# A vision tower with causal attention: output and feed-forward products over two weight panels at once, and products in halves between the attention steps

## The chip, the cores and the metric

One Trainium2 chip; the program runs on 8 cores, each with 4 of the 32 images. The metric is the device time of the slowest core in microseconds (us). Times, spans and clocks are of one profiled execution unless a median is named.

## The reference

```python
h = token_kernel(log_dt, Lambda, x, 1024)          # 32 images, 128 tokens, 1024 wide
h = concatenate([cls_tok, h], axis=1)              # 129 tokens
h = h + attention(layernorm(h))                    # 32 heads of 32, 8 key heads, causal, rotary
h = h + layernorm(h) @ (sum_k alphas_k * bases_k).T
```

`token_kernel` is the real part of a sum over 64 exponentials per token. The attention's selection of chunks leaves every causal position in at this length, so it is plain causal softmax. Everything is float32.

## The kernel before

**Precision.** A product of two float32 operands is made from three matmuls: each operand is split into a high part (float32r) and a low part (the rest), and high x high, low x high, high x low are summed in PSUM (`three`, L1314 to L1320). The activations' parts are `th` and `tl` (`ch`, `cl` for the class token). The weights come in 14 panels of 1024 x 256: 0 values, 1 keys, 2 to 5 queries, 6 to 9 output, 10 to 13 feed-forward. A panel is loaded into one of two staging buffers (SyncE, L1001 on), ScalarE copies its high part ("split", L1111), VectorE (panels to 8, L1237) or POOL (9 to 13, four instructions, L1053) subtracts for the low part ("low"). There are four places for split panels and a fifth, `after_queries`, that is free once the last scores are made. SyncE loads panel n into its buffer when the low part of panel n - 2 is done.

**Order.** After a prelude (tokens, feed-forward weights, norms of the first rows) every engine walks the same list `SEQ` of steps, made by `schedule` (L758), and does its own share of each step, in order; semaphores join them. Attention is 8 units (4 images times 2 halves of the heads) in four quarters each. For unit u TensorE makes the scores (L1412), VectorE masks them and takes the row extreme (L1260, L1264, a quarter each, "sc"), ScalarE exponentiates ("ex"), TensorE transposes ("t", L1423, one PSUM bank `pT`, copied out by ScalarE, L1151), multiplies with the values ("pv", L1440), and the rows are divided: VectorE makes reciprocals ("on", L1272), POOL spreads them ("rb", L1080), TensorE turns them ("a", L1431), ScalarE copies them to `ob` ("ac", L1121), VectorE multiplies ("am", L1276), ScalarE and VectorE split the result into `th`, `tl` ("al" L1128, "tl" L1248). The steps of different units overlap: quarter j of round u holds scores of unit u, transposes of u - 1, values of u - 2.

**Fill.** The table `fill` (written by hand) puts other items into the quarters: value, key and query products, output products o(panel, image, half) of 12 matmuls, class-token output products `oc` on sums of a panel that POOL makes ("sums", L1069: three additions), statistics and norms of finished rows ("ms", "m", with POOL's rstd, L1043), and their transposes `y` (copied high by ScalarE, L1115; low by VectorE, L1251). Behind attention come the rest of the output products, the feed-forward products f(panel, image) of 24 matmuls and one for the class token, fc. An item is evicted by VectorE (o and f: L1303, added to `x`), and SyncE stores each f piece.

**Banks.** `banks_of` (L835) hands out PSUM banks to the items by turns: two (`pI`) from the first value product to the last "pv", four outside. An item waits until the one before it in its bank is taken (L1336).

```python
s += [("f", 0, 0), ("m", 3), ("split", 12), ("f", 0, 1), ("low", 12), ("f", 0, 2), ("y", 3, 0), ("split", 13), ("f", 1, 0), ("y", 3, 1)]
s += [("f", 1, 1), ("low", 13), ("fc",), ("f", 0, 3), ("f", 1, 2), ("f", 1, 3)]
```

## Time and profile before

| | us |
|---|---|
| median of 3 runs | 319.14 (318.44 to 319.16) |
| profiled execution: span of the slowest core | 317.7 |
| spans of all eight cores | 312.5 to 317.7 |
| busy, slowest core: TensorE / VectorE / ScalarE / POOL | 264.6 / 206.6 / 163.5 / 153.3 |

The profiled execution's own time is its span, 317.7 us from the first to the last instruction; what lies around it shows as 1.4 us to the median. A matmul's busy time is longer than the step from one to the next, since they are pipelined; steps are read from the start times. The prelude ends near 86 us, attention runs from about 136 to 254 us, and the last products end at 315 us.

### The profile page before, as it was taken

The numbers are of one execution on the slowest core, as the hardware profiler recorded it, in microseconds if no ns is written. First come the engines' busy times: TensorE is split into PE (matmuls) and PEld (weight loads), VectorE is DVE, ScalarE is ACT, GpSimd is POOL, SyncE is SP. The second block draws the span as 40 slices with busy tenths as digits, with TensorE's granted clock in tenths as the row PEclk, the third lists the DMA queues.
The fourth block names the chain that finished last, engine by engine and source line by source line (L and its number), as shares of the span: only waits on it lengthen the run. The fifth ranks groups of instructions, "written<-read, shape, count | busy, mean of one in ns | idle before, by whom it ended". The sixth has DMA issues, their size and how long they took to land.

```text
span 317.7 us, 7669 instructions; the slowest of 8 cores (312.5 to 317.7 us)
## 1 busy us (share of the span) xinstructions
PE 264.6 (83%) x3084; PEld 238.5 (75%) x3084; DVE 206.6 (65%) x373; ACT 163.5 (51%) x446; POOL 153.3 (48%) x127
## 2 busy tenths in 40 slices
PE   0076539766599999999998599999999989999996
PEld 0076528666499988997876378877887879999996
DVE  0999978799845744376949977896897654321111
ACT  2799906288606040047868768877987624200000
POOL 3478989999810475831596672100010437660000
PEclk9998556799789999999999979999999999999999
DMA  5938988774572572303123124000000030511111
GB/s 111 375 133 290 358 270 267 219 246 124 129 244 88 144 274 112 134 0 110 37 120 134 33 100 135 2 2 0 3 3 0 2 132 2 182 38 50 35 50 52
DMA packets 17203, 37.66 MB, mean 119 GB/s; under 512 B 9840, under 2 KB 12432, under 8 KB 13840
## 3 DMA queue, kind: packets, MB, share of 16 engines
q1 hardware_dynamic: 15872, 28.76, 28.5%
q0 software_dynamic: 1152, 8.39, 7.4%
q8 instruction: 25, 0.41, 0.5%
q14 instruction: 10, 0.08, 0.1%
q10 hardware_dynamic: 144, 0.02, 0.0%
HBM read 24.57 MB, written 8.40 MB: 104 GB/s over the span
## 4 chain that ended last, share of the span: by engine, by line
PE 65%; DVE 10%; POOL 9%; ACT 6%; issue 5%; DMA 5%; DVEq 0%; ACTq 0%; POOLq 0%
PE pI L1318 35%; PE pS L1318 16%; PE pT L1423 4%; PE pS L1412 2%; PE pO L1440 2%; DMA logdt<-in_log_dt 2%; POOL work L416 2%; POOL after_queries L1053 2%; DMA wfs<-x_tok 2%; POOL C L385 2%; ACT pr L1139 1%; PE pI L1352 1%; POOL work L417 1%; DMA x_tok<-xk 1%; PE pW L718 1%
## 5 line engine op out<-in xcount | busy, mean ns | idle before, releaser
L1139 ACT ACTIVATE pr<-pr,top 128x128 f32<-128x128 f32 x128 | 49.5, 394 | 22.9 <-DVE top L1264 22.9
L1318 PE MATMUL pI<-w,th 128*128 128x256 f32 x208 | 39.2, 288 | 1.3 <-DVE x L1303 1.2
L698 PE MATMUL pW<-pick,base 128*128 128x32 bf16 x768 | 21.1, 184 | 22.4 <-POOL pick L367 17.6
L698 PEld LDWEIGHTS pW<-pick,base 128*128 128x128 bf16 x768 | 20.5, 102 | 22.9 <-POOL pick L367 17.7
L1303 DVE TENSOR_TENSOR x<-pI,x 128x256 f32<-128x256 f32 x37 | 15.5, 420 | 31.5 <-PE pI L1318 31.5
L718 PE MATMUL pW<-work 128*64 128x64 f32 x512 | 21.2, 243 | 16.4 <-DVE work L680 8.4
L1318 PEld LDWEIGHTS pI<-w,th 128*128 128x128 f32 x208 | 32.3, 191 | 2.5 <-DVE x L1303 1.5
L718 PEld LDWEIGHTS pW<-work 128*64 128x64 f32 x512 | 19.1, 155 | 18.1 <-issue 14.9
L1091 POOL TENSOR_TENSOR rs<-rs,rope 128x512 f32<-128x512 f32 x9 | 15.5, 1721 | 31.1 <-DVE rs L1205 19.2
L1318 PE MATMUL pI<-w,tl 128*128 128x256 f32 x104 | 29.4, 282 | 0.0
L1318 PE MATMUL pI<-wh,th 128*128 128x256 f32 x96 | 28.9, 301 | 0.0
L1151 ACT ACTIVATE pt<-pT 128x512 f32<-128x512 f32 x32 | 18.9, 591 | 19.1 <-PE pT L1423 15.9
L1318 PE MATMUL pI<-wl,th 128*128 128x256 f32 x96 | 27.7, 288 | 0.0
L1318 PE MATMUL pI<-wh,tl 128*128 128x256 f32 x96 | 27.6, 288 | 0.0
L1080 POOL COPY last_tokens<-rec 128x512 f32<-128x512 f32 x8 | 6.8, 854 | 37.2 <-DVE rec L1272 37.2
L1139 ACT ACTIVATION_READ_ACCUMULATOR pr<-pr,top 128x1 f32 x128 | 24.7, 193 | 0.0
L1264 DVE TENSOR_REDUCE top<-pr 128x4 f32<-128x516 f32 x32 | 22.1, 691 | 1.1
L1260 DVE TENSOR_TENSOR pr<-pS,mask 128x512 f32<-128x512 f32 x32 | 21.5, 672 | 2.0 <-PE pS L1412 2.0
L1423 PE MATMUL pT<-ident,pr 128*128 128x128 f32 x128 | 19.7, 276 | 2.9 <-ACT pt L1151 2.7
L1318 PEld LDWEIGHTS pI<-wh,th 128*128 128x128 f32 x96 | 18.9, 197 | 3.7 <-issue 3.7
L1318 PE MATMUL pI<-th,w 128*128 128x512 f32 x64 | 20.8, 396 | 0.0
L1318 PEld LDWEIGHTS pI<-w,tl 128*128 128x128 f32 x104 | 19.9, 191 | 0.0
(245 smaller groups left out, 776.3 us busy)
## 6 DMA issues: line engine op xcount, KB each, us to landing
stage<-in_panels SPq DMA_DIRECT2D x10, 1024.0 KB, 6.2
base<-in_bases POOLq DMA_DIRECT2D x8, 1024.0 KB, 9.6
wf<-wfs SPq DMA_DIRECT2D x4, 1024.0 KB, 6.7
stage<-wf SPq DMA_DIRECT2D x4, 1024.0 KB, 4.9
x<-x_tok SPq DMA_DIRECT2D x4, 512.0 KB, 9.9
out_tokens<-x SPq DMA_DIRECT2D x16, 128.0 KB, 1.8
x_tok<-xk SPq DMA_DIRECT2D x10, 128.0 KB, 4.0
wfs<-x_tok SPq DMA_DIRECT2D x2, 512.0 KB, 4.3
```

The lines of the kernel that those rows point to most:

```text
L385: G_.tensor_tensor(t[:], t[:], mpart("C"), ALU.mult).then_inc(scaled, 1)
L698: last = nc.tensor.matmul(pW[n % 2 if n < LATE else 1][:, i, OB * b:OB * (b + 1)], base[n % NBASE][:, b, P * i:P * (i + 1)], pick[:, NPART ...
L718: last = nc.tensor.matmul(pK[i % 2][64 * r:64 * r + NB * NA, q * NBT:(q + 1) * NBT], G[u][:, h * NB * NA:(h + 1) * NB * NA], b[u][:, h * N ...
L1080: nc.gpsimd.tensor_copy(recb.rearrange("p (m j d) -> p m j d", m=4, j=4), rec[u % 2][:].rearrange("p (j m) -> p m j", m=4).unsqueeze(3) .b ...
L1091: nc.gpsimd.tensor_tensor(both(rs[r % 2][:]), both(rs[r % 2][:]), sin, ALU.mult).then_inc(sin_done, 1)
L1139: last = nc.scalar.activation(v, v, ACT.Exp, scale=-1.0, bias=top[par][:, 4 * j + m:4 * j + m + 1], accum_out=sums[par][:, 4 * j + m:4 * j ...
L1151: nc.scalar.activation(pt[j][:], pT[:], ACT.Copy).then_inc(pt_copied, 1)
L1260: V_.tensor_tensor(v, four(pS[j]), mask[:].unsqueeze(1).broadcast_to([P, 4, T]), ALU.add).then_inc(masked, 1)
L1264: V_.tensor_reduce(tops(top[par], j), with_zero(pr[par], j), AX.X, ALU.min).then_inc(top_ready, 1)
L1303: V_.tensor_tensor(res, bank[:, 0:PW], res, ALU.add).then_inc(item_taken, 1)
L1318: last = nc.tensor.matmul(out, lhs(a, i), rhs(b, i), start=(i == blocks.start and k == 0), stop=(i == blocks.stop - 1 and k == 2))
L1423: last = nc.tensor.transpose(pT[:, m * T:(m + 1) * T], pr[u % 2][:, c:c + T], ident[:])
```

## The change

The output panels are read two at a time: panels of a pair lie in two neighbouring places (`w01`, `w23`) and one matmul streams 256 columns of each, 512 in all. Feed-forward panels 11 and 12 are joined likewise; 10 and 13 stay alone. The host swaps the last two output panels in the order of loading (`O_COLUMNS`), so that they lie right. In attention, query and output products are cut into two halves of the contraction, ("part", step) and step, which stand in different quarters; a part opens the bank and the item closes it. Several splits, low parts and sums stand in other quarters, and the low part of panel 11 is made by VectorE.

```diff
             dve.wait_ge(mem["split_high"], 1)
-            V.tensor_tensor(mem["w1"][:, 1].rearrange("p i n -> p (i n)"), mem["stage"][1][:],
-                            mem["w1"][:, 0].rearrange("p i n -> p (i n)").bitcast(F32),
+            V.tensor_tensor(mem["w01"][:, 1, 1].rearrange("p i n -> p (i n)"), mem["stage"][1][:],
+                            mem["w01"][:, 1, 0].rearrange("p i n -> p (i n)").bitcast(F32),
                             ALU.subtract).then_inc(key_low, 1)
...
 CLS = NB
-VECTOR_SPLITS = range(F_PANEL - 1)
+VECTOR_SPLITS = (*range(F_PANEL - 1), F_PANEL + 1)
...
     y = lambda tile: [("y", tile, 0), ("y", tile, 1)]
-    o = lambda b, half, *panels: [("o", p, b, half) for p in panels]
+    o = lambda b, half, pair: [("o", pair, b, half)]
+    part = lambda step: [("part", step[0])]
+    q = lambda block: [("q", block)]
     s = [("ns", 2), ("n", 2), ("ns", 3), ("ck",), ("kp", 0), ("n", 3)] + x(2) + [("kp", 1)] + x(3) + [("split", 2)]
     fill = {
-        (0, 0): [("v", 2), ("sums", 6)], (0, 1): [("v", 3), ("split", 5)], (0, 2): [("low", 5), ("q", 4)],
-        (1, 0): [("split", 6)], (1, 1): [("low", 6), ("q", 5)], (1, 2): [("split", 7), ("sums", 7), ("q", 6)], (1, 3): [("low", 7)],
-        (2, 0): [("oc", 0), ("split", 8)], (2, 1): [("q", 7), ("sums", 8)], (2, 2): [("low", 8), ("split", 9)], (2, 3): [("oc", 1)],
-        (3, 0): o(0, 0, 0) + [("low", 9)], (3, 1): o(0, 0, 1) + [("sums", 9)], (3, 2): [("oc", 2)],
-        (3, 3): o(0, 0, 2),
-        (4, 0): o(1, 0, 0), (4, 1): o(1, 0, 1) + o(0, 0, 3), (4, 2): [("oc", 3)] + o(1, 0, 2) + [("ms", CLS)], (4, 3): o(1, 0, 3) + [("m", CLS)],
-        (5, 0): y(CLS)[:1] + o(2, 0, 0), (5, 1): o(2, 0, 1), (5, 2): y(CLS)[1:] + o(2, 0, 2), (5, 3): o(2, 0, 3),
-        (6, 0): o(0, 1, 0), (6, 1): o(0, 1, 1), (6, 2): o(0, 1, 2), (6, 3): o(0, 1, 3) + [("ms", 0)],
-        (7, 0): o(1, 1, 0) + [("m", 0)], (7, 1): o(1, 1, 1), (7, 2): o(1, 1, 2) + y(0)[:1], (7, 3): o(1, 1, 3) + [("ms", 1)],
-        (8, 0): y(0)[1:] + o(2, 1, 0) + [("m", 1)], (8, 1): o(2, 1, 1) + y(1)[:1],
-        (8, 2): o(2, 1, 2) + y(1)[1:] + [("split", 10), ("low", 10)], (8, 3): o(2, 1, 3) + [("ms", 2)] + o(3, 0, 0),
+        (0, 0): [("v", 2), ("sums", 6)], (0, 1): [("v", 3), ("split", 5)], (0, 2): [("low", 5)] + part(q(4)), (0, 3): q(4),
+        (1, 0): part(q(5)) + [("split", 6)], (1, 1): q(5) + [("low", 6)], (1, 2): part(q(6)) + [("split", 7), ("sums", 7)],
+        (1, 3): q(6) + [("low", 7)],
+        (2, 0): [("oc", 0), ("split", 8)] + part(q(7)), (2, 1): q(7) + [("sums", 8)], (2, 2): [("split", 9)], (2, 3): [("oc", 1)],
+        (3, 0): part(o(0, 0, 0)) + [("low", 8)], (3, 1): o(0, 0, 0) + [("sums", 9), ("low", 9)], (3, 2): [("oc", 2)],
+        (3, 3): part(o(0, 0, 1)),
+        (4, 0): o(0, 0, 1), (4, 1): part(o(1, 0, 0)), (4, 2): o(1, 0, 0) + [("oc", 3), ("ms", CLS)], (4, 3): part(o(1, 0, 1)) + [("m", CLS)],
+        (5, 0): y(CLS)[:1] + o(1, 0, 1), (5, 1): part(o(2, 0, 0)), (5, 2): y(CLS)[1:] + o(2, 0, 0), (5, 3): part(o(2, 0, 1)),
+        (6, 0): o(2, 0, 1), (6, 1): part(o(0, 1, 0)), (6, 2): o(0, 1, 0), (6, 3): o(0, 1, 1) + [("ms", 0)],
+        (7, 0): part(o(1, 1, 0)) + [("m", 0)], (7, 1): o(1, 1, 0), (7, 2): part(o(1, 1, 1)) + y(0)[:1] + [("split", 10), ("low", 10)],
+        (7, 3): o(1, 1, 1) + [("ms", 1)],
+        (8, 0): y(0)[1:] + part(o(2, 1, 0)) + [("m", 1)], (8, 1): o(2, 1, 0) + y(1)[:1],
+        (8, 2): part(o(2, 1, 1)) + y(1)[1:], (8, 3): o(2, 1, 1) + [("ms", 2)],
     }
...
     last = UNITS - 1
-    s += [("pv", last), ("m", 2)] + o(3, 0, 1) + [("am", last), ("al", last)] + o(3, 0, 2) + [("tl", last)]
-    s += y(2)[:1] + o(3, 0, 3) + y(2)[1:]
-    s += o(3, 1, 0) + [("split", 11), ("low", 11)] + o(3, 1, 1) + o(3, 1, 2) + o(3, 1, 3) + [("ms", 3)]
-    s += [("f", 0, 0), ("m", 3), ("split", 12), ("f", 0, 1), ("low", 12), ("f", 0, 2), ("y", 3, 0), ("split", 13), ("f", 1, 0), ("y", 3, 1)]
-    s += [("f", 1, 1), ("low", 13), ("fc",), ("f", 0, 3), ("f", 1, 2), ("f", 1, 3)]
-    s += [("f", p, b) for p in range(2, 4) for b in range(NB)]
+    s += o(3, 0, 0) + [("pv", last), ("m", 2), ("am", last), ("al", last)] + o(3, 0, 1) + [("tl", last)]
+    s += y(2) + o(3, 1, 0) + [("split", 11), ("low", 11)] + o(3, 1, 1) + [("ms", 3), ("split", 12)]
+    s += [("f", 0, 0), ("m", 3), ("low", 12), ("f", 0, 1), ("f", 0, 2), ("y", 3, 0), ("split", 13), ("fc",), ("y", 3, 1)]
+    s += [("f", 0, 3), ("f", 1, 0), ("low", 13)] + [("f", 1, b) for b in range(1, NB)] + [("f", 3, b) for b in range(NB)]
     return s
...
             latest[turn] = step
+            if ("part", step) in seq:
+                assert before[step] is None or seq.index(before[step]) < seq.index(("part", step))
     return bank, before
...
-def panel_of(step):
+def panels_of(step):
     kind = step[0]
-    first = {"cv": V_PANEL, "v": V_PANEL, "ck": K_PANEL, "k": K_PANEL, "q": Q_PANEL, "o": O_PANEL, "f": F_PANEL, "fc": F_PANEL}
-    if kind not in first:
-        return None
-    return first[kind] + (step[1] // 2 if kind == "q" else step[1] if kind in ("o", "f") else 0)
+    if kind in ("cv", "v"):
+        return (V_PANEL,)
+    if kind in ("ck", "k"):
+        return (K_PANEL,)
+    if kind == "q":
+        return (Q_PANEL + step[1] // 2,)
+    if kind == "o":
+        return (O_PANEL + 2 * step[1], O_PANEL + 2 * step[1] + 1)
+    if kind == "f":
+        return {0: (F_PANEL,), 1: (F_PANEL + 1, F_PANEL + 2), 3: (F_PANEL + 3,)}[step[1]]
+    return (F_PANEL,) if kind == "fc" else ()
+O_COLUMNS = (0, 1, 3, 2)
+def columns_of(step):
+    if step[0] == "o":
+        return slice(2 * PW * step[1], 2 * PW * (step[1] + 1))
+    if step[0] == "oc":
+        return slice(PW * O_COLUMNS[step[1]], PW * (O_COLUMNS[step[1]] + 1))
+    return slice(PW * step[1], PW * (step[1] + len(panels_of(step))))
...
         stage, panel_loaded = mem["stage"], mem["panel_loaded"]
-        wh = [mem[f"w{i}"][:, 0] for i in range(2)] + [sb(f"wh{i}", [P, IC, PW], F32R)[:] for i in range(2, RING)]
-        wl = [mem[f"w{i}"][:, 1] for i in range(2)] + [sb(f"wl{i}", [P, IC, PW], F32R)[:] for i in range(2, RING)]
+        w01, w23 = mem["w01"], sb("w23", [P, 2, 2, IC, PW], F32R)
+        wh, wl = ([t[:, i, k] for t in (w01, w23) for i in range(2)] for k in range(2))
         ident, mask = mem["ident"], mem["mask"]
...
                     sp.wait_ge(item_taken, ITEM[step] + 1)
-                    _, p, b = step
-                    sp.dma_start(io["out"][b, :, panel_cols(p)], x[:, b, panel_cols(p)]).then_inc(stored, 16)
+                    b, c = step[2], columns_of(step)
+                    sp.dma_start(io["out"][b, :, c], x[:, b, c]).then_inc(stored, 16)
                     stores += 1
...
-                    dve.wait_ge(item_taken, ITEM[("oc", 3) if tile == CLS else ("o", 3, tile, 1)] + 1)
+                    dve.wait_ge(item_taken, (ITEM["oc", 3] if tile == CLS else LAST_O[tile]) + 1)
                 for h in range(2):
...
                     elif kind in ("o", "f"):
-                        p, b = step[1:3]
-                        res = x[:, b, panel_cols(p)]
+                        c = columns_of(step)
+                        res = x[:, step[2], c]
                         if kind == "o":
                             dve.wait_ge(x_loaded, 16 * NB)
-                        V_.tensor_tensor(res, bank[:, 0:PW], res, ALU.add).then_inc(item_taken, 1)
+                        V_.tensor_tensor(res, bank[:, 0:c.stop - c.start], res, ALU.add).then_inc(item_taken, 1)
                     else:
-                        width = PW if kind == "oc" else P
-                        c0 = PW * step[1] if kind == "oc" else 0
-                        res = xc[0:CW, c0:c0 + width]
-                        V_.tensor_tensor(res, bank[0:CW, 0:width], res, ALU.add).then_inc(item_taken, 1)
+                        c = columns_of(step) if kind == "oc" else slice(0, P)
+                        res = xc[0:CW, c]
+                        V_.tensor_tensor(res, bank[0:CW, 0:c.stop - c.start], res, ALU.add).then_inc(item_taken, 1)
-            def three(out, lhs, rhs, blocks=range(IC)):
+            def three(out, lhs, rhs, blocks=range(IC), whole=None):
+                whole = whole or blocks
                 for i in blocks:
                     for k, (a, b) in enumerate(((0, 0), (0, 1), (1, 0))):
-                        last = nc.tensor.matmul(out, lhs(a, i), rhs(b, i), start=(i == blocks.start and k == 0),
-                                                stop=(i == blocks.stop - 1 and k == 2))
+                        last = nc.tensor.matmul(out, lhs(a, i), rhs(b, i), start=(i == whole.start and k == 0),
+                                                stop=(i == whole.stop - 1 and k == 2))
                 return last
...
-            def item(step):
-                kind, number = step[0], ITEM[step]
-                bank = item_banks[BANK[step]]
+            def weights(step):
+                panels = panels_of(step)
+                if panels[0] == K_PANEL:
+                    pe.wait_ge(mem["key_panel_low"], 1)
+                else:
+                    pe.wait_ge(split_low, panels[-1] + 1)
+                if len(panels) == 1:
+                    return wh[place_of(panels[0])], wl[place_of(panels[0])]
+                t = w01 if 0 in map(place_of, panels) else w23
+                return [t[:, :, k].rearrange("p s i n -> p i s n") for k in range(2)]
+            def open_bank(step):
                     pe.wait_ge(item_taken, ITEM[BEFORE[step]] + 1)
-                panel = panel_of(step)
-                if panel is not None:
-                    if panel == K_PANEL:
-                        pe.wait_ge(mem["key_panel_low"], 1)
-                    else:
-                        pe.wait_ge(split_low, panel + 1)
-                    W = (wh[place_of(panel)], wl[place_of(panel)])
+            def product(step, part=None):
+                kind, bank = step[0], item_banks[BANK[step]]
+                W = weights(step)
+                whole = range(4 * step[3], 4 * step[3] + 4) if kind == "o" else range(IC)
+                middle = (whole.start + whole.stop) // 2
+                blocks = {None: whole, 0: range(whole.start, middle), 1: range(middle, whole.stop)}[part]
+                if kind == "q":
+                    c = P * (step[1] % 2)
+                    return three(bank[:], lambda k, i: W[k][:, i, c:c + P], lambda k, i: X[k][:, i, :], blocks, whole)
+                b = step[2]
+                if kind == "o":
+                    pe.wait_ge(attended, UNIT.index((b, step[3])) + 1)
+                else:
+                    pe.wait_ge(item_taken, ITEM["y", b, 1] + 1)
+                out = bank[:] if len(panels_of(step)) == 2 else bank[:, 0:PW]
+                return three(out, lambda k, i: X[k][:, i, tile_cols(b)], lambda k, i: W[k][:, i], blocks, whole)
+            def item(step):
+                kind = step[0]
+                bank = item_banks[BANK[step]]
+                begun = ("part", step) in SEQ
+                if not begun:
+                    open_bank(step)
+                if kind in ("ck", "cv", "v", "fc"):
+                    W = weights(step)
                 if kind in ("x", "y"):
...
                     last = key_part(step[1], KEY_PARTS[1])
-                elif kind == "q":
-                    c = P * (step[1] % 2)
-                    last = three(bank[:], lambda k, i: W[k][:, i, c:c + P], lambda k, i: X[k][:, i, :])
-                elif kind in ("o", "f"):
-                    b = step[2]
-                    blocks = range(4 * step[3], 4 * step[3] + 4) if kind == "o" else range(IC)
-                    if kind == "o":
-                        pe.wait_ge(attended, UNIT.index((b, step[3])) + 1)
-                    else:
-                        pe.wait_ge(item_taken, ITEM["y", b, 1] + 1)
-                    last = three(bank[:, 0:PW], lambda k, i: X[k][:, i, tile_cols(b)], lambda k, i: W[k][:, i, :], blocks)
+                elif kind in ("q", "o", "f"):
+                    last = product(step, 1 if begun else None)
                 elif kind == "oc":
...
                     item(step)
+                elif kind == "part":
+                    open_bank(step[1])
+                    product(step[1], 0)
                 elif kind == "kp":
...
             mem["mag"] = early.enter_context(nc.sbuf_tensor("mag", [P, 2 * IC * PW], F32))
+            early.enter_context(nc.sbuf_tensor("second_panel_room", [P, 2 * IC * PW], F32))
             mem["base"] = [early.enter_context(nc.sbuf_tensor(f"base{i}", [P, IC * ROWS], BF16)) for i in range(4)]
-        for name, shape in (("w0", [P, 2, IC, PW]), ("th", [P, IC, ROWS]), ("tl", [P, IC, ROWS]), ("w1", [P, 2, IC, PW]),
+        for name, shape in (("w01", [P, 2, 2, IC, PW]), ("th", [P, IC, ROWS]), ("tl", [P, IC, ROWS]),
                             ("ch", [P, IC, CW]), ("cl", [P, IC, CW])):
...
             "cls": lay(turn(f(cls_tok).reshape(D), c, 0)),
-            "panels": lay(np.concatenate([panels(turn(wqkv, c, 0)), panels(turn(wot, c, 1))])),
+            "panels": lay(np.concatenate([panels(turn(wqkv, c, 0)), panels(turn(wot, c, 1))[list(O_COLUMNS)]])),
             "bases": lay(bases.reshape(K, D // OB, OB, D).transpose(0, 2, 1, 3)).reshape(P, D // OB, D),
```

## Rows read from the trace of the kernel before

**Rows 1.** The cores: span and mean granted clock, the slowest one.
```profile
core 3: 317.7 us, clock 0.941
```

**Rows 2.** The page's chain that ended last, by engine.
```profile
PE 65%; DVE 10%; POOL 9%; ACT 6%; issue 5%; DMA 5%; DVEq 0%; ACTq 0%; POOLq 0%
```

**Rows 3.** Two stretches of TensorE: us, busy (instructions), granted clock, DMA share, GB/s.
```profile
178.40:183.00 4.60, 1.68 (x16) 0.95 0.35 85
183.20:186.60 3.40, 3.40 (x22) 0.59 0.40 169
```

**Rows 4.** The chain in order of time: start us, us, what.
```profile
167.95 5.48 PE pI L1318 x24
...
183.41 2.79 PE pI L1318 x12
...
195.21 1.64 PE pI L1318 x12
...
251.48 5.03 POOL after_queries L1053 x4
...
281.81 4.36 PE pS L1318 x48
...
286.17 5.76 PE pI L1318 x48
```

**Rows 5.** TensorE's timeline: start us, us, operation, [idle before, releaser].
```profile
150.87 0.63 PE L1423 MATMUL pT<-ident,pr 128*128 128x128 f32 x4 [0.78 <-ACT pt L1151]
...
181.99 1.42 PE L1440 MATMUL pO<-pt,V 128*32 128x512 f32 x8 [2.30 <-ACT ob L1121]
...
190.86 0.48 PE L1318 MATMUL pI<-w,th 128*128 128x256 f32 x2
...
234.70 0.48 PE L1318 MATMUL pI<-w,th 128*128 128x256 f32 x2
```

**Rows 6.** The waits of TensorE from 190 us on: total us, times, longest.
```profile
PE pI L1352 <- DVE xn L1194: 1.3, 1, 1.3
PE pI L1318 <- DVE x L1303: 1.2, 2, 0.8
PE pI L1352 <- DVE x L1303: 0.5, 1, 0.5
```

**Rows 7.** VectorE: its low parts (ns min/median/max), then its timeline.
```profile
L1237 DVE TENSOR_TENSOR w<-stage,w x3: 2278/2291/3358, 125.8 to 177.1; 128x2048 fp32r<-128x2048 f32 x3
...
180.41 0.74 DVE L1248 SCALAR_TENSOR_TENSOR tl<-ob,vcol,th 128x512 fp32r<-128x512 f32 x1
...
183.44 0.69 DVE L1264 TENSOR_REDUCE top<-pr 128x4 f32<-128x516 f32 x1
...
186.57 0.68 DVE L1276 TENSOR_TENSOR ob<-pO,ob 128x512 f32<-128x512 f32 x1
...
187.37 0.25 DVE L1272 RECIPROCAL rec<-ecls 128x16 f32<-128x16 f32 x1
...
236.40 0.41 DVE L1303 TENSOR_TENSOR x<-pI,x 128x256 f32<-128x256 f32 x1
...
244.72 0.81 DVE L1194 TENSOR_SCALAR xn<-x,mv,rstd 128x1024 f32<-128x1024 f32 x1
...
279.60 0.69 DVE L1251 TENSOR_TENSOR tl<-pI,th 128x512 fp32r<-128x512 f32 x1 [0.64 <-ACT th L1115]
```

**Rows 8.** POOL's timeline in unit 3.
```profile
180.63 5.36 POOL L1053 TENSOR_TENSOR w<-stage,w 128x512 fp32r<-128x512 f32 x4 [2.29 <-DVE w L1237]
...
188.26 1.27 POOL L1069 TENSOR_TENSOR wsum<-stage 128x512 f32<-128x512 f32 x1
...
189.61 2.98 POOL L1069 TENSOR_TENSOR wsum<-wsum,stage 128x512 f32<-128x512 f32 x2
```

**Rows 9.** ScalarE's timeline, around panel 10 and in the last stage.
```profile
249.49 1.91 ACT L1111 ACTIVATE after_queries<-stage 128x2048 fp32r<-128x2048 f32 x1
...
278.97 0.60 ACT L1115 ACTIVATE th<-pI 128x512 fp32r<-128x512 f32 x1 [0.91 <-PE pI L1352]
```

More of the change, by code:

```diff
@@ L421, in _ @@
             pool.wait_ge(key_low, 1)
-            G_.tensor_tensor(mem["w0"][:, 1].rearrange("p i n -> p (i n)"), mem["stage"][0][:],
-                             mem["w0"][:, 0].rearrange("p i n -> p (i n)").bitcast(F32),
+            G_.tensor_tensor(mem["w01"][:, 0, 1].rearrange("p i n -> p (i n)"), mem["stage"][0][:],
+                             mem["w01"][:, 0, 0].rearrange("p i n -> p (i n)").bitcast(F32),
                              ALU.subtract).then_inc(mem["split_low"], 2)
@@ L532, in _ @@
                         act.wait_ge(a2_scaled, A_CUTS)
-                    nc.scalar.activation(mem[f"w{k}"][:, 0].rearrange("p i n -> p (i n)"), mem["stage"][k][:],
+                    nc.scalar.activation(mem["w01"][:, k, 0].rearrange("p i n -> p (i n)"), mem["stage"][k][:],
                                          ACT.Copy).then_inc(mem["split_high"], 1)
@@ L876, in transformer @@
     for step, number in ITEM.items():
-        if panel_of(step) is not None:
-            LAST_USE[panel_of(step)] = number
+        for panel in panels_of(step):
+            LAST_USE[panel] = number
     BANK, BEFORE = banks_of(SEQ)
+    LAST_O = {b: max(number for step, number in ITEM.items() if step[0] == "o" and step[2] == b) for b in range(NB)}
     NORMS = {step: i for i, step in enumerate(s for s in SEQ if s[0] in ("n", "m"))}
@@ L969, in transformer @@
         tile_cols = lambda b: slice(T * b, T * (b + 1))
-        panel_cols = lambda p: slice(PW * p, PW * (p + 1))
         four = lambda bank: bank[:].rearrange("p (i t) -> p i t", i=4)
```

## The prediction

> **What bounds the kernel now.** I read the cores first: the slowest core's span is 317.7 us [rows 1], 1.4 us under the median of the runs shown (319.14), so a sum made on this trace is added to 319.14. A change of about 0.3% (1 us) is what a measurement of this kernel can tell from none. Next the chain of work that ended last: TensorE holds 65% of it, VectorE 10% [rows 2]. In its later two thirds it is nearly all TensorE, so the question is which of its columns get cheaper and where it is made to wait. The chain in order of time prices the products: 24 matmuls of 512 columns take 5.48 us, 228 ns each, and 48 of 256 columns take 5.76 us, 120 ns each [rows 4]. TensorE's own timeline shows where it waits: 0.78 us for a transpose copy in unit 1, 2.30 us for ScalarE's copy ob before the value product of unit 1 [rows 5]; it was busy for 1.68 of 4.60 us there, and behind that the granted clock is 0.59 over a stretch of 3.4 us [rows 3], that is mostly the 1.2 GHz level. After 190 us its waits are few: 1.2 and 0.5 us for evictions, 1.3 us for normed rows [rows 6].
>
> **Width.** The output products become 16 accumulations of 12 matmuls of 512 columns in place of 32 of 12 matmuls of 256; the feed-forward products of panels 11 and 12 do the same over 24 matmuls a tile. That is 192 and 96 pairs, each 2 x 120 - 228 = 12 ns cheaper [rows 4]: 288 x 12 ns = 3.4 us less, all of it on the TensorE path. The right-hand operand now comes from two stretches of 256 columns; the trace has no such operand in a 512-column matmul. Bounds: 0 us gained (if it goes at 240 ns) to 3.4; I take 3.4, since the q products with 512 columns are its nearest row. The Trainium skill, TensorE: Matmul & The Clock Gate, section Back-to-back issue gap, gives an isolated gap of N/2.4 + 2.5 ns. By it a pair would save only 2.5 ns, and the whole would be an estimated 0.7 us in place of 3.4. This case's rows, 120 and 228 ns, do not follow it, so the rows are used. On VectorE 32 evictions of 0.42 us become 16 of about 0.69, off the path and costed at nothing; where one now gates a product it stands below.
>
> **Queries in halves.** Half of q5 now stands between the first two transposes of unit 1, where TensorE waited 0.78 us for the copy [rows 5]; four more restarts of a product behind transposes cost up to 0.2 each (1.64 us for twelve matmuls in place of 1.44 [rows 4]), of which I take 0.08, since part of it is the tail of what is ahead. -0.5 us. Bounds -0.8 to +0.3.
>
> **Low part of panel 8 moved.** Before, VectorE makes it (the one of 3358 ns at 177.1) straight ahead of tl of unit 0 at 180.41 [rows 7], and ScalarE's ob, hence the value product, waits for that tl. Moved behind the first two maskings of unit 3, it lets tl and all after it start 3.3 us sooner and most of the 2.30 us wait goes. What is late next is the low part of panel 9.
>
> **Low part of panel 9 moved, and needed sooner.** This is the term that decides. Before, POOL makes it in unit 3, quarter 0 (180.63, 5.36 us) [rows 8], ahead of the spreading of the reciprocals and of the sums of panel 9. Now it stands behind both in quarter 1. And the product over the second pair of panels, opened in quarter 3, waits for panels 8 and 9 together; before, quarter 3 had panel 8 alone (190.86) [rows 5] and panel 9's piece stood a unit later. POOL's chain: the second masking's reduction ended at 184.13 [rows 7], now at 180.9; low of panel 8 behind it, 2.3 us (the median; 3.36 is the other bound) [rows 7]: 183.2; from the multiplication of ob (186.57) to the end of the reciprocal (187.62) it is 1.05 us [rows 7]: 184.2; from there through the spreading (to 188.26) and the three sums (to 192.59) it is 5.0 us [rows 7, 8]: 189.2; the low part 5.2 us (5.03 in the chain, 5.36 here) [rows 4, 8]: 194.4. So the product starts 3.5 us later than the 190.86 of before, though TensorE would be there at 190.86 - 2.30 - 1.15 (twelve matmuls behind the value product in 2.79 us at the low clock, 1.64 at the full one [rows 4]) = 187.4: it stands still for about 7 us. Nothing covers that: behind the waiting part stand the scores of unit 4, and VectorE and ScalarE have nothing without them. +3.5 us; bounds +2.5 (low of 8 at once in a free VectorE, 5.0 for the rest) to +5.
>
> **Clock behind that hold.** Behind 2.30 us of waiting the trace shows one stretch of 3.4 us at a clock of 0.59 [rows 3], which cost 1.15 us for the 12 matmuls at its head [rows 4]. That loss is already inside the 190.86. After 7 us of idleness I take one such stretch again with a little more work in it: +1.4 us. Bounds 0 to 3.4 (two stretches).
>
> **Two banks.** Inside attention the items take turns on two PSUM banks, and a part opens its bank earlier than the whole piece did. Counting the turns gives three places where the bank was left by the item just before. Unit 5, quarter 1: the part behind o(1,0,1), about 0.35 us. Unit 7, quarter 2: the part of o(1,1,1) wants the bank of o(1,1,0), whose eviction VectorE reaches at 236.40 [rows 7] and which now takes 0.69: free at 237.0, where TensorE is ready at 234.70 [rows 5]: 2.3 us. Unit 8, quarter 2: the part of o(2,1,1) wants the bank of the first y of tile 1, released after a ScalarE copy (0.60) and a VectorE subtraction (0.69) [rows 7, 9], with about 0.4 of transposes beside them: 1.0 us. Together 3.65, against 1.2 + 0.5 of eviction waits that go [rows 6]: +1.95 us. Bounds 0 to +2.5.
>
> **Split and low part of panel 10 moved from unit 8 to unit 7.** The ScalarE copy is 1.91 us [rows 9], now ahead of the copy of the transposes and of ob, where that engine has little to spare; POOL's 5.03 us [rows 4] now stand ahead of the rstd of tile 1 and the spreading of unit 7, and VectorE waits in order for that rstd (its norm of tile 1 was at 244.72 [rows 7]; the low part would end near 246). Both lie partly beside the bank wait of quarter 2. Bounds 0 to 2.5; +1.2 us. In return nothing is ahead of the rstd of tile 2, and the wait of 1.3 us for its rows goes [rows 6]; the chain value product, ob, al, tl before o(3,1,0) is covered by only one product of 2.7 us, which leaves about 0.6: -0.7 us.
>
> **The last stage.** Panel 11's low part goes to VectorE, 2.3 to 3.4 us, queued ahead of an eviction and the statistics of tile 3, which TensorE needs 8 us later: nothing. SyncE loads panel 12 earlier than before, panel 13 behind the low part of 11; both land in time. But the second y of tile 3 now stands just ahead of f(0,3), with fc ahead of it. ScalarE copies y (0.60), splits panel 13 (1.91), copies y again (0.60), VectorE subtracts (0.69) [rows 7, 9]: 3.9 us with the handovers, against fc (4.36 - 2.88 = 1.5) [rows 4] and about 0.4 of transposes on TensorE. +2.0 us; bounds +1.2 to +2.2. The last piece and its store stay as they were.
>
> **Sum.** -0.5 + 3.5 + 1.4 - 3.4 + 1.95 + 1.2 - 0.7 + 2.0 = +5.45, say 5.5 us: a profile of 323.2 and a median of 324.6 us.
>
> **Rivals.** (a) Faster: the hold is not there. If POOL had the low part of panel 9 done when TensorE comes at 187.4, the place of the old 190.86 would be 3.4 us earlier, and no slow clock would follow: 5.45 - 3.5 - 1.4 - 3.4 = -2.85, 316.3 us. For it speaks that only the order of POOL's queue ties the low part to the reciprocal; against it that this order is written out, with 10 us of work from the reciprocal's end to the low part's. It decides where the product starts before 190.3. 0.15. (b) The hold is real but the waits from unit 5 on (banks, panel 10, second y: 5.15 us) hide in one another, so that 1.5 are left: 321. 0.15. (c) They hide entirely, and the clock costs nothing: 5.45 - 5.15 - 1.4 = -1.1, 318.0 us, and with 1 us of the clock's 1.4 left it is 319.0. 0.15. (d) Worse: two slow stretches (+2.0) and low of panel 8 at 3.4 us (+1.1): 327.7. 0.10. (e) The change does not do what it says: the operand in two stretches goes at the old pace, +3.4: 328. 0.05. My forecast: 0.40.
>
> **Numbers.** Faster by over 0.3%: (a) and a part of (c), 0.2. Within: the rest of (c), 0.1. Slower: 0.7. The range goes from (a)'s 316.3, just left out, to (e)'s 328: 317.0 to 328.0.
>
> **What would show it.** In the profile after: 512-column o products at 228 ns; a wait of TensorE of 6 to 7.5 us just ahead of the first product over panels 8 and 9, released by POOL's L1053 line, near 194 us, with a lower granted clock behind it; a wait of 2 us on an eviction in unit 7; one of 2 us before f(0,3) on a VectorE subtraction; no wait of 2.3 us on ob in unit 1. Wrong if POOL's subtraction for panel 9 ends before TensorE comes, or if the attention units between run longer than before with TensorE waiting for ScalarE throughout.

## The result and the profile after

The changed kernel takes 331.09 us (median; 329.79 to 332.0) against 319.15 us of the kernel before on the same chip: a ratio of 1.0336 [1.0294, 1.0378]. That is 12 us slower, 3 us beyond the upper end of the range. The direction was forecast, and 5.45 of the 12 us. Medians below are over all executions of a run; the ratios, with their 95% interval in brackets, leave out those in which a part of the chip was in a slower state, with a low granted clock in many stages.

Engines and chain of the slowest core of the kernel after, from its page:

```profile
span 328.0 us, 7043 instructions; the slowest of 8 cores (323.6 to 328.0 us)
...
PE 265.2 (81%) x2796; PEld 223.6 (68%) x2796; DVE 206.9 (63%) x354; ACT 163.4 (50%) x446; POOL 146.3 (45%) x123
...
PE 55%; DVE 18%; issue 12%; ACT 6%; POOL 5%; DMA 3%; DVEq 0%; ACTq 0%; POOLq 0%
```

Against [rows 2] TensorE's share of the chain fell from 65 to 55% and VectorE's rose from 10 to 18%. TensorE executes 288 fewer matmuls, 3084 before and 2796 now (one for each joined pair), and is nevertheless busy for 265.2 us against 264.6; the median over the cores is 263.9 against 264.6. With 3.4 us less work by width, that is 4 us of matmuls that ran slower on this core, and some 3 on the median one.

The waits of TensorE from 140 us to the end, same core (engine, line, what it waited for; total us, times, longest):

```profile
PE pI L1341 <- issue: 7.7, 1, 7.7
PE pI L1341 <- DVE tl L1274: 3.3, 2, 1.9
PE pI L1341 <- DVE x L1326: 2.5, 2, 2.2
PE pT L1470 <- ACT pt L1174: 2.3, 4, 1.2
PE pS L1459 <- DVE QT L1240: 1.5, 1, 1.5
PE pO L1487 <- ACT ob L1144: 0.7, 1, 0.7
PE pI L1341 <- DVE tl L1271: 0.7, 1, 0.7
PE pI L1341 <- DVE xc L1330: 0.3, 1, 0.3
```

They add up to 19.0 us. The same view of before, over the same stretch, has 2.7 us on pt, 2.3 on ob [rows 5], 0.6 on QT and the 3.0 of [rows 6]: 8.6 us. So the waits grew by 10.4 us. The hold forecast at 7 us (TensorE standing still for the low part of panel 9) is the first line, and the two waits forecast at 2.3 and 2.0 are the 2.2 and the 1.9. On TensorE's timeline (start us, us, operation, idle before and its releaser):

```profile
184.63 0.60 PE L1478 MATMUL pO<-ident,last_tokens 128*128 128x128 f32 x4
192.95 1.19 PE L1341 MATMUL pI<-w,th 128*128 128x512 f32 x2 [7.71 <-issue]
...
241.91 0.73 PE L1341 MATMUL pI<-w,th 128*128 128x512 f32 x2 [2.20 <-DVE x L1326]
...
287.25 0.47 PE L1341 MATMUL pI<-after_queries,th 128*128 128x256 f32 x2 [1.92 <-DVE tl L1274]
```

The page names no releaser for the hold, but POOL's and VectorE's timelines do. POOL, in unit 3:

```profile
183.05 0.61 POOL L1103 COPY last_tokens<-rec 128x512 f32<-128x512 f32 x1 [6.76 <-DVE rec L1295]
183.62 1.28 POOL L1092 TENSOR_TENSOR wsum<-stage 128x512 f32<-128x512 f32 x1
184.97 2.98 POOL L1092 TENSOR_TENSOR wsum<-wsum,stage 128x512 f32<-128x512 f32 x2
187.92 4.93 POOL L1076 TENSOR_TENSOR w<-stage,w 128x512 fp32r<-128x512 f32 x4
```

POOL stands idle for 6.76 us until the reciprocal comes ("rec", what the attention rows are divided by). Only then does it spread the reciprocals, sum panel 9 and make its low part, which ends at 192.85, 0.1 us before TensorE starts. VectorE, ahead of that reciprocal:

```profile
175.08 1.75 DVE L1271 SCALAR_TENSOR_TENSOR tl<-ob,vcol,th 128x512 fp32r<-128x512 f32 x1
...
179.73 2.28 DVE L1260 TENSOR_TENSOR w<-stage,w 128x2048 fp32r<-128x2048 f32 x1
...
182.73 0.25 DVE L1295 RECIPROCAL rec<-ecls 128x16 f32<-128x16 f32 x1
```

The clock in the hold, over the stretches behind the three waits, and in one of the last stage (us, busy (instructions), granted clock, DMA share, GB/s):

```profile
188.00:192.90 4.90, 0.00 (x0) 0.58 0.00 0
193.00:199.00 6.00, 6.00 (x46) 0.50 0.50 175
241.90:245.30 3.40, 3.39 (x15) 0.72 0.03 7
287.30:291.10 3.80, 3.80 (x20) 0.56 0.00 0
302.70:313.60 10.90, 10.90 (x51) 1.00 0.13 50
```

On this core the 6 us behind the hold all ran at the 1.2 GHz level; on the seven others the low clock ended 2.8 to 3.5 us behind the hold. A part of the stretches of 3.4 and 3.8 us did too, on every core but core 3. Before had one low stretch in all between 150 us and the end of the products, behind the wait on ob: 3.4 us long on five cores [rows 3] and 6.8 on three. The last line is one of two in which the chain has the wide products of panels 11 and 12:

```profile
291.85 10.89 PE pS L1341 x48
302.74 10.88 PE pI L1341 x48
```

That is 227 ns a matmul at the full clock. An operand that comes from two stretches of 256 columns costs no more than the 228 ns of [rows 4].

**Landmarks.** The cores reach attention at different times (141 to 151 us, by core and run), which moves whole spans. So the kernels are compared by us behind each core's own start of the scores of unit 1, as the median of the 8 cores. The values are start times of TensorE's timeline:

| kernel | scores u3 | scores u4 | scores u7 | value product u7 | last matmul ends |
|---|---|---|---|---|---|
| before | 29.0 | 44.1 | 79.9 | 104.3 | 166.6 |
| after | 29.3 | 49.9 | 86.0 | 117.1 | 179.2 |

5.8 us are lost up to the scores of unit 4, 0.3 from there to those of unit 7 and 6.7 between the scores and the value product of unit 7 (1.3 of these are o work that the changed kernel does earlier), and 0.2 come back behind it.

### The profile page after: what moved, and what is told of

It is laid out like the page before. It is cut to its first block, busy times and chain, and to the rows that moved or that the text cites. A ratio compares the mean times of both kernels' runs of the same rounds, so it can differ in the third digit from the quotient of the medians.

```text
span 328.0 us, 7043 instructions; the slowest of 8 cores (323.6 to 328.0 us)
## 1 busy us (share of the span) xinstructions
PE 265.2 (81%) x2796; PEld 223.6 (68%) x2796; DVE 206.9 (63%) x354; ACT 163.4 (50%) x446; POOL 146.3 (45%) x123
## 4 chain that ended last, share of the span: by engine, by line
PE 55%; DVE 18%; issue 12%; ACT 6%; POOL 5%; DMA 3%; DVEq 0%; ACTq 0%; POOLq 0%
PE pI L1341 28%; PE pS L1341 15%; DVE pr L1283 3%; PE pW L718 2%; ACT pr L1162 2%; PE pS L1459 2%; DMA logdt<-in_log_dt 2%; PE pT L1470 2%; PE pW L698 2%; DVE w L1260 2%; POOL C L385 1%; PE pO L1487 1%; DMA x_tok<-xk 1%; DVE x L1326 1%; DVE tl L1271 1%
## 5 line engine op out<-in xcount | busy, mean ns | idle before, releaser
L1341 PE MATMUL pI<-w,th 128*128 128x512 f32 (+1 forms) x240 | 65.9, 364 | 12.7 <-issue 7.7
L1341 PEld LDWEIGHTS pI<-w,th 128*128 128x128 f32 x240 | 40.9, 193 | 22.1 <-issue 11.3
L1341 PE MATMUL pI<-w,tl 128*128 128x512 f32 (+1 forms) x120 | 42.3, 353 | 0.0
L1326 DVE TENSOR_TENSOR x<-pI,x 128x512 f32<-128x512 f32 (+1 forms) x21 | 13.1, 622 | 30.3 <-PE pI L1341 30.3
L1341 PE MATMUL pI<-th,w 128*128 128x512 f32 x96 | 31.8, 397 | 0.0
L1134 ACT ACTIVATE w<-stage 128x2048 fp32r<-128x2048 f32 x11 | 20.8, 1914 | 13.6 <-DMA stage<-in_panels 9.2
L1341 PEld LDWEIGHTS pI<-w,tl 128*128 128x128 f32 x120 | 23.1, 193 | 3.2
L1341 PE MATMUL pS<-th,w 128*128 128x256 f32 (+1 forms) x96 | 22.2, 320 | 0.0
L1066 POOL TENSOR_TENSOR rstd<-mv,minus_half 128x1 f32<-128x1 f32 (+1 forms) x7 | 3.9, 551 | 38.5 <-DVE mv L1205 38.5
L1341 PEld LDWEIGHTS pI<-th,w 128*128 128x128 f32 x96 | 18.0, 188 | 4.0 <-issue 0.4
```

The costliest lines, as they stand in the source:

```text
L1134: nc.scalar.activation(wh[place_of(n)].rearrange("p i n -> p (i n)"), stage[n % 2][:], ACT.Copy).then_inc(split_high, 1)
L1326: V_.tensor_tensor(res, bank[:, 0:c.stop - c.start], res, ALU.add).then_inc(item_taken, 1)
L1341: last = nc.tensor.matmul(out, lhs(a, i), rhs(b, i), start=(i == whole.start and k == 0), stop=(i == whole.stop - 1 and k == 2))
```

## The experiments

Each part of the change that was priced as a loss was put back alone. Theory A is that the waits stand on TensorE's path one by one; its rivals let them hide in each other. Each expectation states its own numbers.

**Hold undone.** Both low parts stand where before had them.

```diff
-(2, 2): [("split", 9)],
+(2, 2): [("low", 8), ("split", 9)],
-(3, 0): part(o(0, 0, 0)) + [("low", 8)], (3, 1): o(0, 0, 0) + [("sums", 9), ("low", 9)],
+(3, 0): part(o(0, 0, 0)) + [("low", 9)], (3, 1): o(0, 0, 0) + [("sums", 9)],
```

> The changed kernel with the low parts of panels 8 and 9 and the sums of 9 back in their old quarters. Theory A (the 7.7 us hold before the first product over panels 8 and 9 costs what it shows, less the 2.3 us wait on ob that comes back): the hold is gone, the wait on ob of about 2.3 us is back, the scores of unit 4 start 44 to 45 us behind those of unit 1 in place of 49.9, and the time falls by 5 to 6 us, to 325 to 326. Rival B (VectorE and ScalarE set the pace of attention, so that a hold only takes their slack): the hold goes and other waits of unit 4 and 5 grow, the time falls by less than 2 us.

324.65 us, 1.0154 [1.0112, 1.0195], so 6.4 us below the kernel after by the medians and 5.8 by the two ratios; the landmarks give 42.9 at the scores of unit 4 (−7.0) and 171.9 at the end (−7.3), more than expected. The wait of 7.7 us is gone and the one of before is back, 3.0 us on ob. Behind it six cores kept the full clock; cores 0 and 4 did not, like all cores before the change, and reach the scores of unit 4 at 44.3 and 45.5. So the hold, net of the wait that it replaces and with its clock, costs 4.4 to 5.6 us where that wait has its low clock too and 7.0 where it has none: about half of the loss.

**Second y of tile 3 ahead of panel 13's split.**

```diff
-("y", 3, 0), ("split", 13), ("fc",), ("y", 3, 1)]
+("y", 3, 0), ("y", 3, 1), ("split", 13), ("fc",)]
```

> The changed kernel with the second y of tile 3 ahead of the split of panel 13 and of fc. Theory A (each wait of about 2 us also brings a stretch at the lower granted clock, which costs 1.6 us more): the wait of 1.9 us before f(0,3) falls to under 0.3, no stretch at the lower clock near 288 us, the time falls by 3.5 us. Rival B (only the wait counts, the lower clock comes anyway): 1.9 us.

329.19 us, 1.0298 [1.0255, 1.0342]. The drop of 1.9 us is too near the width of the interval to decide. The landmarks do, and for theory A: nothing changes up to the value product of unit 7 (117.2) and the end comes at 176.0, 3.2 us sooner. The wait of 1.9 us is gone, and behind f(0,3) no core has a low clock any more.

**Panel 10 back in unit 8.**

```diff
-(7, 2): part(o(1, 1, 1)) + y(0)[:1] + [("split", 10), ("low", 10)],
+(7, 2): part(o(1, 1, 1)) + y(0)[:1],
-(8, 2): part(o(2, 1, 1)) + y(1)[1:],
+(8, 2): part(o(2, 1, 1)) + y(1)[1:] + [("split", 10), ("low", 10)],
```

> The changed kernel with split and low part of panel 10 back in unit 8, quarter 2. Theory A (they hold ScalarE's copies and the rstd of tile 1 in unit 7 and 8): the copies of unit 7 come 1.9 us sooner, the waits on y and on copies in unit 8 fall by 1.5 to 3 us, but the rstd of tile 2 waits behind POOL again and y of tile 2 by 1 to 3 us, since less work covers it now than before the change: net -2 to +1 us. Rival B (panel 10 is beside other waits in both places): within 0.5 us.

329.54 us, 1.0307 [1.0246, 1.0367]; the end comes at 176.9, 2.2 us sooner (priced at 1.2). Not all of it is panel 10's. The wait of 1.9 us before f(0,3) is still there on every core, but behind it the clock fell only on core 1, whose last matmul ends at 179.0 us; the others end at 176.3 to 177.1. In waits alone panel 10's place is worth 0.8 us on the median core: 1.4 less between the scores and the value product of unit 7, 0.6 more behind it.

**No bank opened early in units 7 and 8.**

```diff
-(7, 2): part(o(1, 1, 1)) + y(0)[:1] + ...
+(7, 2): y(0)[:1] + ...
-(8, 2): part(o(2, 1, 1)) + y(1)[1:],
+(8, 2): y(1)[1:],
```

> The changed kernel without the parts of o(1,1,1) and o(2,1,1) ahead of their quarter: both are made whole in unit 7 and unit 8, quarter 3. Theory A (the part waits for the bank that the item just ahead of it left): the waits of 2.2 and 1.4 us go, and with the first the stretch at the lower clock near 244 us; 2 to 4.5 us less, of which some comes back as a longer quarter 3. Rival B (VectorE and ScalarE are late by that much there anyway, and the wait moves to the next transposes and value products): under 1 us.

327.61 us, 1.0239 [1.0192, 1.0285]; the end comes at 175.1 (−4.1). The waits of 2.2 and 1.4 us for a bank are gone. On most cores the waits for pt in 230 to 262 us grow from 1.3 to 2.4.

**All four.**

> The four edits together (low parts of 8 and 9 back, the second y ahead of the split, panel 10 back, no early banks). Theory A (the waits and the stretches at the lower clock that they bring are the whole of the loss, and they add up): from the scores of unit 1 to the end it is 179.2 us after the change, less 7.3, 3.2, 4.0 and 2.2 by the four single edits, some of it shared: 162 to 165 in place of 166.6 before the change, a time of 315 to 318 us. Rival B (undoing one wait uncovers the next, the edits do not add): 168 to 172, 320 to 324 us.

318.46 us, 0.9976 [0.9947, 1.0005]; the end comes at 165.2, just outside theory A's 162 to 165. The four single gains add up to 16.8 us of landmark, and together they bring 14.0. Of the missing 2.8 us, 1.6 stand at the scores of unit 4 (44.5, against 42.9 with the hold alone undone): here six cores have the low clock behind the wait on ob and two have not, there it was two and six. So the edits are nearly additive, and the four carry the whole loss. What is left of the change gains 1.4 us on before's 166.6, where the forecast's gains (width, halves, end of attention) came to 4.6. Up to the scores of unit 7 it is 0.5 us behind before (80.4 against 79.9); the gain comes behind them (84.8 against 86.7). A part of the shortfall is in its waits:

```profile
PE pT L1470 <- ACT pt L1174: 3.0, 5, 1.2
PE pO L1487 <- ACT ob L1144: 3.0, 1, 3.0
PE pS L1459 <- DVE QT L1240: 1.5, 1, 1.5
```

ob has 3.0 where before has 2.3 and QT 1.5 where it has 0.6. The rest of the shortfall wasn't separated.

**A 2 us wait put into the kernel before.** The kernel before, with the last stage's order of the change:

```diff
-... ("y", 3, 0), ("split", 13), ("f", 1, 0), ("y", 3, 1)]
-s += [("f", 1, 1), ("low", 13), ("fc",), ("f", 0, 3), ("f", 1, 2), ("f", 1, 3)]
+... ("y", 3, 0), ("split", 13), ("fc",), ("y", 3, 1)]
+s += [("f", 0, 3), ("f", 1, 0), ("f", 1, 1), ("low", 13), ("f", 1, 2), ("f", 1, 3)]
```

> The kernel before the change with one thing of it: in the last stage fc stands ahead of the second y of tile 3 and f(0,3) right behind that y. Theory A (one wait of 1.9 us brings a stretch at the lower clock): a new wait of about 1.9 us before f(0,3), a stretch at the lower clock behind it, and 3.2 to 3.5 us more from the scores of unit 1 to the end. Rival B (the wait alone): 1.9 us more and full clock throughout. Rival C (hidden here): under 0.5 us.

322.19 us, 1.0076 [1.0047, 1.0105]. All cores have the wait:

```profile
PE pI L1318 <- DVE tl L1251: 1.9, 1, 1.9
```

Behind it three cores (2, 4, 5) have a low clock and five have not. The same 2 us of cores 2 and 3:

```profile
279.50:281.50 2.00, 2.00 (x15) 0.73 0.00 0
...
279.50:281.50 2.00, 2.00 (x19) 1.00 0.19 64
```

Up to the value product of unit 7 the cores are those of before: some reach it at 104.2 to 104.3 us and some, with a longer low clock in unit 3, at 105.3 to 105.4, in both kernels. Before, the last matmul then ends at 166.6 and 167.7. Now it ends at 170.1 on cores 2, 4 and 5 (+3.5), at 168.9 on core 3 (+2.2) and at 169.8 on the four of 105.3 and more (+2.1). So theory A holds on three cores and rival B on five: the wait alone costs 2.1 to 2.2, and the clock behind it another 1.3 to 1.4 us on the cores that get it.

**No parts.** All four edits, and every product in one whole piece, in or next to the quarter in which the kernel before has the last piece of the pair (the queries in their quarter of before).

> As the kernel with all four edits, but no product is cut: o and q products are made whole, 512 columns wide, each in the quarter in which the last piece of the pair stood before the change. Theory A (the cut products fill the gaps behind transposes that the whole ones leave open): waits on ScalarE's copy of the transposes grow, 1 to 3 us slower than with parts. Rival B (TensorE's queue is the bound wherever the pieces stand): within 0.7 us of it.

319.75 us, 1.0022 [0.9998, 1.0046]; the end comes at 167.5, 2.3 us behind the 165.2 with parts and 0.9 behind before. The waits for pt are the reason, 8.3 us (core 0) where all four have 3.0:

```profile
PE pT L1467 <- ACT pt L1171: 8.3, 12, 1.2
```

Width alone gains nothing: TensorE's 3.4 us less work turn into waits for ScalarE's copies, since fewer places have a product to cover them.

**Low part of panel 8 behind tl.** All four edits, but low 8 stands a quarter later: `(2, 2): [("split", 9)], (2, 3): [("oc", 1), ("low", 8)]`.

> As the kernel with all four edits, but VectorE makes the low part of panel 8 right behind tl of unit 0 and the eviction of oc 1, not ahead of them. Theory A (the wait of 3.0 us on ob in unit 1 comes from that low part alone): that wait falls under 0.8 us, the stretch at the lower clock behind it goes on all cores, and the time falls by 0.5 to 2 us, not by 3, since the spreading of the reciprocals of unit 2 stays where it is. Rival B (the low part then holds the maskings of unit 3 instead): no change or up to 1 us slower.

316.18 us, 0.9871 [0.9829, 0.9913]; the end comes at 162.8, 2.4 us sooner, a little more than expected. The wait on ob falls from 3.0 to 0.9 us in all, and no core has a low clock in attention or behind it, up to the last matmul. Of the 3.8 us by which it is ahead of before, 2.9 are there at the scores of unit 4 (41.2 against 44.1). The edit needs no wide product, and no run puts it alone into the kernel before.

**The hold put into the kernel before.** Low 8 at (3, 0), low 9 at (3, 1), and o(0,0,3), which reads panel 9, in the place of o(0,0,2):

```diff
-(3, 0): o(0, 0, 0) + [("low", 9)], (3, 1): o(0, 0, 1) + [("sums", 9)],
+(3, 0): o(0, 0, 0) + [("low", 8)], (3, 1): o(0, 0, 1) + [("sums", 9), ("low", 9)],
-(3, 3): o(0, 0, 2),
+(3, 3): o(0, 0, 3),
-(4, 1): o(1, 0, 1) + o(0, 0, 3),
+(4, 1): o(1, 0, 1) + o(0, 0, 2),
```

> The kernel before the change, 256 columns and nothing cut, with one thing of it: VectorE's low part of panel 8 behind the first maskings of unit 3, POOL's low part of panel 9 behind the sums of 9 in quarter 1, and the piece of panel 9 in quarter 3 in place of that of panel 8. Theory A (the order on the queues alone makes the hold): TensorE waits 7 to 8 us before the piece of panel 9, the wait on ob of 2.3 us falls under 1, the scores of unit 4 start near 49.5 us behind those of unit 1 in place of 44.1 to 45.2, and the time rises by 4.5 to 6 us. Rival B (it takes the joined pair, since a single panel's piece leaves other work to go on with): a rise of less than 2 us.

327.22 us, 1.0221 [1.0171, 1.0271]; the scores of unit 4 stand at 50.5, and it is 7.3 us more at the last matmul's end (173.9), more than the 4.5 to 6 expected. Without a single wide product TensorE has the same hold:

```profile
194.35 0.77 PE L1318 MATMUL pI<-w,th 128*128 128x256 f32 x2 [7.83 <-issue]
```

So it is the order in VectorE's and POOL's queues, with a consumer of panel 9 in unit 3, and neither the width nor the halves. All 8 cores show 10.2 us of low clock around it.

**Queries whole.** The kernel of the low part behind tl, with each q product in one piece.

> The fastest version so far (low part of panel 8 behind tl) with the query products whole and in their quarters of before. Theory A (cutting them costs VectorE's queue: the rotation of q6 comes later and holds the rest): the scores of unit 3 start 29.0 us behind those of unit 1 in place of 29.3, a copy wait of 0.8 us is back in unit 1, the time is the same within 1 us. Rival B (the parts fill gaps worth having): 1 to 2 us slower.

315.12 us, 0.9861 [0.9823, 0.9899]; the end comes at 162.5 against 162.8, and the scores of unit 3 stand at 29.0, as before. This is the fastest kernel of the study by the landmark (the ratios of the two lie within each other's interval): 1.4% below before, and by the ratios of the two to before 4.6% below after. Of its 4.1 us on before, 3.2 are there at the scores of unit 4 (40.9 against 44.1). Halving the queries brings nothing.

**Panel 10 in unit 7 again, alone.** The kernel of the low part behind tl with split and low of panel 10 at (7, 2).

> The fastest version so far with split and low part of panel 10 in unit 7, quarter 2, where the change has them. Theory A (there they delay ScalarE's copies and POOL's rstd of tile 1): the value product of unit 7 starts 2 to 3 us later behind the scores of unit 1, of which about 1 comes back since the rstd of tile 2 no longer waits; 1 to 2 us slower. Rival B (without the bank wait beside it there is slack for it): within 0.5 us.

316.91 us, 0.9901 [0.9861, 0.9942]. The landmark says 164.2 against 162.8 (+1.4), all of it there at the value product of unit 7, which was expected 2 to 3 us later, and pt's waits grow from 4.3 to 5.4 us. The time alone (+0.7) doesn't tell the two kernels apart. In neither has a core a low clock in attention or behind it, up to the last matmul, so this is the cleaner price of panel 10's place.

## Why the prediction missed

**The two steps that failed.** The first is the clock: the prediction had one term for it, behind the hold, and none behind the waits of 2.3 and 2.0 us that it forecast itself. The low clock behind those two costs 3.0 to 3.4 us. The second is the gains: 4.6 us by width, halves and the end of attention were put on TensorE's path whole, and 1.4 came.

**Width** held as a price and not as a gain: 227 ns a matmul, so the 3.4 us are gone from TensorE's work, and rival (e) falls. But "all of it on the TensorE path" was wrong: with the four costs out, the kernel gains nothing up to the scores of unit 7, and with uncut products its end is 0.9 us behind before.

**The hold** held in kind and place: a wait of 7.7 us (6 to 7.5 forecast), tied to POOL's low part. POOL's chain from the reciprocal's end to the low part's was 9.9 us (182.98 to 192.85), against 10.2. Rival (a) falls. But the first joint product starts 47.05 us behind the start of the scores of unit 1, against 42.5 before: +4.5 in place of +3.0 (queries −0.5 and hold +3.5). What was wrong is VectorE's queue ahead of the reciprocal. The **Queries in halves**, priced at −0.5, put the scores of unit 3 at 29.3 instead of 28.5; with whole queries these are back at 29.0. And the **Low part of panel 8 moved** counted the long one of 3.36 us as gone and one of 2.3 as new: the 1.0 us between them did not go but passed to the next instruction of VectorE in that place, a tl of 1.75 us where [rows 7] has 0.74. The last section shows what it waits for.

**Clock behind that hold** held in size: from the start of the joint product to the scores of unit 4 it is 2.85 us on all cores, where six matmuls at 228 ns take 1.37, so 1.5 against 1.4. Only core 4 had a second stretch, worth some 1.2 us at the scores of unit 7 (87.2 against a median of 86.0); that is rival (d)'s condition, on one core of eight, and (d) had none behind the rest either. **Behind the two short waits**, given no clock, seven cores had a stretch of 3.4 us each. Core 3 had none and shows their price: its last matmul ends at 175.8 us, the others' at 178.8 to 179.2, so 3.0 to 3.4. The wait put into the kernel before gives 1.3 to 1.4 us a stretch.

**Two banks**: the waits are 0.35, 2.20 and 1.41 us, 3.96 against 3.65 forecast. Taking the last two out gave 4.1 us of landmark, as the clock behind the first goes too.

**Panel 10**: forecast +1.2; +0.8 in waits on the kernel after and +1.4 on the fast one. The term was about right; the 2.2 us of its experiment hold a low clock that went with it.

**The last stage**: a wait of 1.92 us (2.0 forecast), with the clock behind it 3.2 us. **The end of attention** has 0.7 us of wait on tl (0.6 forecast), and the xn wait is gone.

In sum, with the kernel of all four edits as the dividing line: the costs up to the scores of unit 4 are 5.4 us (49.9 − 44.5) against 4.9 forecast (3.5 + 1.4). The costs behind them are 8.6 (129.3 − 120.7) against 5.15 forecast (1.95 + 1.2 + 2.0), so rivals (b) and (c), in which these waits hide, fall; the missing 3.45 are about the size of the clock behind the two short waits. The gains are 1.4 against 4.6. So 5.45 + 0.5 + 3.45 + 3.2 = 12.6, the landmark's loss. In waits alone the count is +10.4 − 3.4 = +7.0 of 12.6, so 5.6 us were no idle time of TensorE, where 1.4 were forecast: low clock for the most part, the rest wasn't separated. Both failed steps made the forecast too small; neither hides the other.

The Trainium skill, TensorE: Matmul & The Clock Gate, section Back-to-back issue gap, gives N/2.4 + 2.5 ns for an isolated matmul at the full clock. The rows, 120 and 227 ns, stay above it at both widths, and the pair's gain of 13 ns is the rows' and not its 2.5.

## What to carry to other kernels

When an operand is joined from two pieces, follow the later piece back through its engine's in-order queue: here one low part, put behind the sums of the same panel, held TensorE for 7.7 us, with or without the wide products. Price a forecast wait of some 2 us of TensorE at its length plus a chance of 1.3 to 1.7 us (this case's figures) for the clock behind it, and count such waits over the whole kernel, not only the longest. When two versions differ by less than that, compare cores whose clock fell at the same waits. Opening an accumulation early covers a copy only where its bank has long been free: look who had it last. Price cheaper matmuls as a gain only where TensorE would not wait anyway: here they became waits for copies in attention. The fastest kernel is 1.4% below before, but 3.2 of its 4.1 us of landmark are won ahead of unit 4, where the wait on ob and its clock went. How much is the width's is not shown, since no run makes that edit alone in the kernel before.

## What was not expected of the hardware

Behind the same wait of 1.9 us the granted clock fell on three cores and stayed at the full level on five, in one execution of one program. In the kernel after it fell on seven of eight, and with panel 10 back on one of eight. Around the hold, 10.2 us of low clock stood on core 4 and 6.8 on the other seven, and in the kernel before with the hold 10.2 on all eight. What decides it is not shown.

One tl of 128x512 took 1.75 us at 175.08, in place of 0.74. The Trainium skill, SBUF — State Buffer, section Who interferes with whom, says that VectorE and GpSimd share one pair of ports under an exclusive lock. The traces agree, once POOL's sums are read one addition at a time. The long tl started inside the first addition below (174.69 to 176.29) and ended 0.55 us behind it; the third line's tl started 0.15 us before the end of an addition (184.97 to 186.24) and lost nothing:

```profile
174.69 1.60 POOL L1092 TENSOR_TENSOR wsum<-wsum,stage 128x512 f32<-128x512 f32 x1
184.97 1.27 POOL L1092 TENSOR_TENSOR wsum<-wsum,stage 128x512 f32<-128x512 f32 x1
186.09 0.74 DVE L1271 SCALAR_TENSOR_TENSOR tl<-ob,vcol,th 128x512 fp32r<-128x512 f32 x1
```

Over all cores of the thirteen kernels, the 676 such tl that start in no addition of POOL's take 0.74 to 0.75 us. The 156 that start in one end 0.55 us behind it (up to 0.61 where it was nearly over), and take up to 1.76. It is the same in kernels with whole queries and with none of the change's wide products. In [rows 7] the low part of 3.36 us started at 177.13 inside such an addition (176.74 to 178.34) and took 1.1 us more than the others. So moving one VectorE instruction out of the way of POOL's sums puts the next one in it.
